# Modulation and gate matmuls moved from unit 0's first turn into the last turns of the attention

## The chip, the cores and the metric

The kernel runs on the 8 cores of one Trainium2 chip. Each core computes one of the 8 sequences, with the same program and the same weights, and the cores don't talk to each other. The metric is the device time of one execution in microseconds, that of the slowest core. A core has a TensorE (PE, matmuls into PSUM), a VectorE (DVE), a ScalarE (ACT), a GpSimd (POOL) and a SyncE (SP), which issues most of the DMA transfers. Each engine takes its instructions in order and waits on semaphores.

## The reference, cut to what matters

One layer with adaptive normalisation: six vectors are made from a condition `c`, and scale, shift and gate an attention (a gated delta rule with 16 key heads and 32 value heads) and a mixture of 16 experts.

```python
mod = (_silu(L0_c) @ L0_wmod).reshape(L0_c.shape[0], 6, 1, -1)
sa, ca, ga, sb, cb, gb = (mod[:, 0], mod[:, 1], mod[:, 2], mod[:, 3], mod[:, 4], mod[:, 5])
ga = (2 * (ga >= 0) - 1) * jnp.maximum(jnp.abs(ga), 0.25)
gb = (2 * (gb >= 0) - 1) * jnp.maximum(jnp.abs(gb), 0.25)
h = _layernorm(x, axis=-1) * (1 + ca) + sa
x = x + ga * _L0_attn_ref(h, ...)
h = _layernorm(x, axis=-1) * (1 + cb) + sb
x = x + gb * _L0_ffn_ref(h, ...)
```

The attention starts from `sa` and `ca`. The other four vectors (`ga`, `gb`, `sb`, `cb`) are wanted only where the attention ends and later.

## The kernel before, in words

`start_phase` loads the constants and the first third of the modulation weights (`wmod`), computes `sa` and `ca`, normalises x and turns it. Its SP program also issues the load of the other two thirds (`wmod_rest`, 1 MB, L147). `attention_phase` follows, then `experts_phase`; between two phases all engines meet.

The attention works in 8 units of two key heads (four value heads). The order of each engine's work is written out by hand in a loop over turns (`for i in TURNS`), in which `at(i - d, stage)` does a stage of unit i - d, so that a turn holds pieces of up to four units, interleaved. TensorE's loop stands at L597, ScalarE's at L796, GpSimd's at L900, VectorE's at L1093. ScalarE counts turns three later and VectorE two later than TensorE, for the same unit. Of a unit, TensorE first projects k, q, z0, v0, z1 and v1, turns the keys to and fro (Kt, Kback), and multiplies keys and queries (`gram`, L454); VectorE multiplies these by decays (`key_products`, `query_products`), GpSimd adds the identity, and the unit lower triangular system of 128 tokens is inverted in six levels of doubling block size (`level`, `update`). Then come the solve with two steps of refinement (`solve`, `residual`), the state handed from the first 128 tokens to the second (`state`, L521, `read_state`), outputs, their normalisation (ScalarE's squares, GpSimd's power and product), their transpose (`turn_outputs`), the gating by silu(z) (`gate_outputs`, L1029) and the output projection (`project_outputs`, L554), which adds up all units in one PSUM bank, `yacc`. At the end VectorE multiplies `yacc` by the gate `ga` and adds it to x (L1143, L1146).

PSUM has eight banks. Bank 0 holds the decay rows (`ab`, `tok`), then the gate rows, then `yacc`. The other seven are cyclic, each with a list of steps that use it in turn (`BANK_ORDER`); `wait_filled`, `wait_emptied` and `wait_free` count these uses.

What is to be moved is done in turn 1, the first turn in which unit 0 is worked on in full and no older unit is there. TensorE does `modulate()` (8 matmuls of one column, L584) into the bank of `S` and `spread_gates()` (4 matmuls of 256 columns, L593) into bank 0, between `spread_decay(0, 1)` and `gram(0, 0)`. VectorE does `take_modulation()` and `take_gates()` (L1048 to L1062) between `first_level` and the convolution of v0 of unit 0; the last instruction clears `yacc`. `state(0)` waits for the modulation to be taken.

The buffer `late` holds `wmod_rest` first; later it is the third buffer of the values V and of silu(z), which units 2 and 5 use.

SP's program in the attention (L381 to L412) is a loop as well: for each n it waits until the projections of unit n - 2 have been taken, then loads the weights of unit n, or for n = 8 and 9 four tiles of expert weights into the place of unit n - 2's; then it waits for an output projection and loads the output weights of unit n - 2.

Of the kernel before, what the change touches and what calls it, by code (L numbers as in the profile page):

```python
# [12 lines left out]
SEQS, T, P = 8, 256, 128  # L13
# [95 lines left out]
def start_phase(nc, k, ins):  # L109
# [6 lines left out]
    with ExitStack() as ctx:  # L116
# [19 lines left out]
        @block.sync  # L136
        def _(sp):
            sp.dma_start(cT[:], ins["cT"]).then_inc(c_in, 16)
            sp.dma_start(k.alog[:], ins["alog"]).then_inc(alog_in, 16)
            sp.dma_start(wmod[:], ins["wmod"]).then_inc(wmod_in, 16)  # L140
            sp.dma_start(k.ident[:], ins["ident"]).then_inc(ident_in, 16)

            sp.dma_start(k.W[0][:].rearrange("p b n -> p (b n)"), ins["wh"][0]).then_inc(k.w_loaded[0], 16)
            for dst, src in consts:
                sp.dma_start(dst[:], src).then_inc(const_in, 16)

            sp.dma_start(k.wmod_rest, ins["wmod_rest"]).then_inc(k.wmod_rest_in, 16)  # L147
            sp.wait_ge(const_in, 16 * len(consts))
# [73 lines left out]
def attention_phase(nc, k, ins):  # L222
# [6 lines left out]
    with ExitStack() as ctx:  # L229
# [63 lines left out]
        rate = k.rate  # L293
        size, sign = (buffer[:, 4:8, :].rearrange("p (w a) t -> p w (a t)", w=2) for buffer in (Y, On))

# [4 lines left out]
        tok = ps[:, 0, T:T + CHUNKS * 3 * NV].rearrange("p (t n) -> p t n", t=CHUNKS)  # L300
        gate_rows = ps[:, 0, :].rearrange("p (w n) -> p w n", w=2)
        place = {b: 1 + i for i, b in enumerate(BANK_ORDER)}

        def bank(step):
            return ps[:, place[STEP[step][0]], :]


        assert BANK_ORDER["P1"][0] == "S"
        mod2 = bank("S")[:, 0:4]

# [42 lines left out]
        def at(n, stage, *args):  # L353

            if 0 <= n < UNITS:
                stage(n, *args)
# [24 lines left out]
        def _(sp):  # L381
# [9 lines left out]
            for n in range(2, UNITS + 2):  # L391
                if n < UNITS:
                    for step in PROJECTIONS:
                        wait_emptied(sp, step, n - 2)
                    load(n)
                if n >= UNITS:

                    for step in PROJECTIONS:
                        wait_emptied(sp, step, n - 2)
                    for r in range((n - UNITS) * F_PER_W, (n - UNITS + 1) * F_PER_W):  # L400
                        sp.dma_start(k.F[r], ins["fw"][r]).then_inc(k.f_early[n - UNITS], 16)
                if n == UNITS:
                    sp.dma_start(k.Ft[:], ins["fwt"]).then_inc(k.tail_loaded, 16)
                    sp.dma_start(k.F2t[:], ins["w2t"]).then_inc(k.tail_loaded, 16)
                    sp.dma_start(k.esel[:], ins["esel"]).then_inc(k.tail_loaded, 16)
                if n >= 4:
                    sp.wait_ge(projected, n - 3)
                    load_wo(n - 2)
# [5 lines left out]
        def _(pe):  # L414
# [106 lines left out]
            def state(n):  # L521
                if n == 0:
                    pe.wait_ge(mod_taken, 1)
                pe.wait_ge(ey_ready, n + 1)
# [53 lines left out]

            def modulate():

                pe.wait_ge(k.wmod_rest_in, 16)
                for i, m in enumerate(range(6, 10)):
                    for h in range(KH):
                        last = pe.matmul(mod2[:, i:i + 1], k.wmod_rest[:, h, (m - 4) * P:(m - 3) * P],  # L584
                                         k.scT[:, h:h + 1], start=(h == 0), stop=(h == KH - 1))
                last.then_inc(mod2_ready, 1)

            def spread_gates():

                pe.wait_ge(tokw_ready, 1)  # L590
                for w, m in ((0, 4), (1, 10)):
                    for h in range(KH):
                        last = pe.matmul(gate_rows[:, w, :], k.scT[:, h:h + 1].broadcast_to([P, P]),  # L593
                                         k.wmod_rest[:, h, (m - 4) * P:(m - 2) * P], start=(h == 0), stop=(h == KH - 1))
                last.then_inc(gates_ready, 1)

            for i in TURNS:  # L597
# [20 lines left out]
                at(i - 3, solve, 1, 1)  # L618
                if i == 1:
                    modulate()  # L620
                    spread_gates()
                at(i - 1, gram, 0)
                at(i - 2, update, 32, 1)
                at(i - 2, update, 32, 0)
                at(i - 3, residual, 2, 1)
                at(i - 1, gram, 1)
                at(i - 2, level, 64, 1)
                at(i - 2, level, 64, 0)
                at(i - 1, project, "v0", 0)
                at(i - 1, project, "v0", 1)  # L630
                at(i - 3, solve, 2, 1)
                at(i - 1, project, "z1", 0)
                at(i - 2, update, 64, 0)
                at(i - 2, update, 64, 1)
                at(i - 1, project, "z1", 1)
                at(i - 3, outputs, 1)
                at(i - 1, start_inverse, 1)
                at(i - 2, solve, 0, 0)
# [3 lines left out]
                at(i - 1, level, 2, 1)  # L642
                at(i - 1, level, 2, 0)
                at(i - 2, residual, 1, 0)
                at(i - 1, turn, "V0t")
                at(i - 1, update, 2, 1)
                at(i - 4, project_outputs, 1, 1)
                at(i - 2, solve, 1, 0)
                at(i - 1, update, 2, 0)
                at(i, project, "k", 0)  # L650
                at(i - 2, residual, 2, 0)
                at(i, project, "k", 1)
                at(i - 1, level, 4, 0)
                at(i - 3, turn_outputs, 0)
                at(i - 1, level, 4, 1)
                at(i - 1, turn, "V1t")
                at(i - 2, solve, 2, 0)
                at(i - 1, update, 4, 0)
                at(i - 3, turn_outputs, 1)
# [5 lines left out]
                at(i - 1, level, 8, 0)  # L665
                at(i - 2, state)
                at(i, project, "q", 0)
                at(i - 1, level, 8, 1)
# [248 lines left out]
        def _(dve):  # L917
# [123 lines left out]
            def take_decays():  # L1041
                dve.wait_ge(rows_turned, 1)
                dve.tensor_copy(k.tokw[:], tok).then_inc(tokw_ready, 1)

            def take_modulation():
# [5 lines left out]
            def take_gates():  # L1051

                dve.wait_ge(gates_ready, 1)
                dve.tensor_copy(k.gates[:], gate_rows).then_inc(gate_step, 1)
# [6 lines left out]
                dve.scalar_tensor_tensor(k.gates[:], sign, -1.0, size, ALU.add, ALU.mult).then_inc(gate_step, 1)  # L1061
                dve.memset(yacc, 0.0).then_inc(y_zeroed, 1)  # L1062

# [29 lines left out]
            for i in TURNS:  # L1093
# [23 lines left out]
                at(i - 3, first_level, 1)  # L1117
                if i == 3:
                    take_modulation()
                    take_gates()  # L1120
                at(i - 3, convolve, "v0", 1)
# [8 lines left out]
                at(i - 3, convolve, "v1", 3)  # L1130
                at(i - 4, take_residual, 2, 0)
                at(i - 3, level, 4, 0)
                at(i - 5, gate_outputs, 0)
# [518 lines left out]
```

## Time and profile before

| what | value |
|---|---|
| time, median of 3 runs (lowest, highest) | 422.05 us (420.31, 422.14) |
| span of the profiled execution, slowest core | 423.9 us |
| spans of the 8 cores | 413.9 to 423.9 us |
| TensorE busy, matmul and weight load | 361.5 us (85%), 330.2 us (78%) |
| VectorE, ScalarE, GpSimd busy | 300.0, 262.9, 210.2 us |
| load of `wmod_rest` | 1024 KB, 8.3 us from issue to landing |
| first phase, attention, experts (core 1) | to 16 us, to 342 us, to 424 us |

The profile is that of one execution, on its slowest core; the page gives its span and no time beside it, and the median of the runs is 1.85 us below that span. A timeline row has the start in us, the time in us that the merged instructions take from the first start to the last end, the engine, the line of the kernel, the operation, output and inputs, the shapes, the count, and in brackets the engine's idle time ahead of it with what ended it. A matmul of float32 is recorded as two instructions. TensorE has two clock levels here, 1.2 and 2.4 GHz; the row PEclk gives the granted share in tenths.

### The profile page before, as it was taken

To read this page: it belongs to the slowest core of one execution; us is meant where nothing else is said; L and a number is where in the kernel's file an instruction comes from. 1 tells how busy PE (TensorE), PEld (TensorE's weight loads), DVE (VectorE), ACT (ScalarE), POOL (GpSimd) and SP (SyncE) were. 2 spreads that over 40 slices of the span, in tenths; PEclk is the share of its full clock that TensorE was granted. 3 is DMA by queue.
4 is the path that set the end of the run, shared out by engine and by line. 5 is a ranking of instruction groups with operands and counts; after the bars stand their busy time and mean duration, and the time that the engine had idled before them with its cause. 6 is when DMAs were issued, how large, how long until landed. Compare 5 with 4: busy or idle time off the path is not lost. (4 is left out here: it accounts for less than half of the span.)

```text
span 423.9 us, 9095 instructions; the slowest of 8 cores (413.9 to 423.9 us)
## 1 busy us (share of the span) xinstructions
PE 361.5 (85%) x3342; PEld 330.2 (78%) x3342; DVE 300.0 (71%) x633; ACT 262.9 (62%) x700; POOL 210.2 (50%) x188
## 2 busy tenths in 40 slices
PE   2517948799999999999999999999877529999996
PEld 2406848688899999999999999997766419989995
DVE  4565397599799699699699799796332157576855
ACT  2534036578887787787787787786725135465553
POOL 0313154365476476476477467453111152678743
PEclk9965586899999999999999999999999677888887
DMA  8830004004004005006006009106010059300000
GB/s 211 274 131 0 2 0 152 0 2 152 2 3 152 2 17 186 2 11 192 2 4 200 2 2 248 32 2 199 3 49 0 2 161 306 130 0 2 0 2 25
DMA packets 8395, 30.31 MB, mean 72 GB/s; under 512 B 1888, under 2 KB 2624, under 8 KB 7200
## 3 DMA queue, kind: packets, MB, share of 16 engines
q1 hardware_dynamic: 8064, 29.22, 22.8%
q8 instruction: 27, 0.44, 0.4%
q10 hardware_dynamic: 288, 0.52, 0.4%
q14 instruction: 16, 0.13, 0.1%
HBM read 29.47 MB, written 0.26 MB: 70 GB/s over the span
## 5 line engine op out<-in xcount | busy, mean ns | idle before, releaser
L866 POOL TENSOR_TENSOR Wl<-W,Wh 128x512 fp32r<-128x512 f32 x47 | 61.3, 1313 | 33.0 <-ACT Wh L685 33.0
L423 PE MATMUL ps<-hh,Wh 128*128 128x256 f32 x192 | 64.1, 334 | 8.2 <-DVE E L950 4.3
L874 POOL TENSOR_TENSOR U<-Araw,ident 128x512 f16<-128x512 f32 (+1 forms) x32 | 40.6, 1282 | 43.4 <-DVE Araw L969 43.4
L424 PE MATMUL ps<-hl,Wh 128*128 128x256 f32 x192 | 57.2, 298 | 0.0
L425 PE MATMUL ps<-hh,Wl 128*128 128x256 f32 x192 | 57.0, 297 | 0.0
L740 ACT ACTIVATE XZ<-ps 128x512 f16<-128x512 f32 x80 | 47.6, 602 | 8.1 <-PE ps L494 8.1
L423 PEld LDWEIGHTS ps<-hh,Wh 128*128 128x128 f32 x192 | 39.4, 205 | 11.2 <-issue 10.9
L928 DVE SCALAR_TENSOR_TENSOR rawv<-ps,W,rawv 128x255 f32<-128x255 f32 (+2 forms) x96 | 41.5, 474 | 0.9
L992 DVE TENSOR_TENSOR N<-ps,mlev 128x256 f16<-128x256 f32 x96 | 38.5, 417 | 5.1 <-PE ps L481 5.0
L748 ACT ACTIVATE Y<-ps 128x512 f32<-128x512 f32 x48 | 28.9, 601 | 20.0 <-PE ps L512 16.1
L424 PEld LDWEIGHTS ps<-hl,Wh 128*128 128x128 f32 x192 | 39.8, 207 | 0.3
L425 PEld LDWEIGHTS ps<-hh,Wl 128*128 128x128 f32 x192 | 39.7, 207 | 0.0
L469 PE MATMUL ps<-Y,U 128*128 128x128 f32 x256 | 35.3, 281 | 3.4 <-issue 3.4
L888 POOL TENSOR_TENSOR oscale<-omean,half 128x4 f32<-128x4 f32 x16 | 17.3, 1081 | 40.8 <-ACT omean L780 40.8
L950 DVE TENSOR_TENSOR_SCAN E<-ps,diagb 128x512 f32<-128x512 f32 x16 | 19.5, 1221 | 22.5 <-PE ps L450 20.3
L562 PE MATMUL ps<-WO,gated 128*128 128x256 f32 x128 | 35.4, 405 | 0.0
L469 PEld LDWEIGHTS ps<-Y,U 128*128 128x128 f32 x256 | 31.6, 191 | 4.6 <-issue 4.2
L1276 PE MATMUL ps_ffn<-hh,Fh 128*128 128x256 f32 x96 | 30.7, 320 | 0.0
L1278 PE MATMUL ps_ffn<-hh,Fl 128*128 128x256 f32 x96 | 29.6, 309 | 0.0
L1277 PE MATMUL ps_ffn<-hl,Fh 128*128 128x256 f32 x96 | 29.6, 309 | 0.0
L685 ACT ACTIVATE Wh<-W 128x512 fp32r<-128x512 f32 x47 | 28.8, 632 | 1.0 <-PEq L116 1.0
L481 PE MATMUL ps<-XZ,U 128*128 128x64 f16 x384 | 24.8, 195 | 1.4 <-ACT XZ L740 1.4
(222 smaller groups left out, 1039.3 us busy)
## 6 DMA issues: line engine op xcount, KB each, us to landing
W<-in_wh SPq DMA_DIRECT2D x8, 1552.0 KB, 8.4
F_rest<-in_fw SPq DMA_DIRECT2D x16, 384.0 KB, 9.8
WO<-in_wo SPq DMA_DIRECT2D x8, 512.0 KB, 3.8
W<-in_fw SPq DMA_DIRECT2D x8, 384.0 KB, 5.3
late<-in_wmod_rest SPq DMA_DIRECT2D x1, 1024.0 KB, 8.3
esel<-in_esel SPq DMA_DIRECT2D x1, 528.0 KB, 9.5
wmod<-in_wmod SPq DMA_DIRECT2D x1, 512.0 KB, 5.9
x<-in_x ACTq DMA_DIRECT2D x1, 256.0 KB, 2.8
```

Of the source, the lines that this page charges most:

```text
L423: pe.matmul(out, Wh[s][:, b, h, :], k.hh[:, h, :], start=(h == 0), stop=False)
L424: pe.matmul(out, Wh[s][:, b, h, :], k.hl[:, h, :], start=False, stop=False)
L425: last = pe.matmul(out, Wl[s][:, b, h, :], k.hh[:, h, :], start=False, stop=(h == KH - 1))
L469: last = pe.matmul(bank(step)[:, q * P:(q + 1) * P], left(q), right(q), start=True, stop=True)
L562: last = pe.matmul(yacc[:, c, :], gated[:, v, j * P:(j + 1) * P], of(WO, n)[:, b, v, :], start=False, stop=True, skip_group_check=True)
L740: ins = act.activation(both, bank(step).rearrange("p (w j b) -> p w j b", w=2, b=b), ACT.Copy)
L866: pool.tensor_tensor(Wl[s][:], projection_weights(n, step), Wh[s][:].bitcast(fp32), ALU.subtract) \
L874: pool.tensor_tensor(out[:, 4 * c:4 * c + 4, :], Araw[:, c].rearrange("p b v t -> p (b v) t"), k.ident[:].unsqueeze(1).broadcast_to([P, 4, ...
L928: last = dve.scalar_tensor_tensor(out[:, b, back:T], src[:, b, 0:T - back], of(W, n)[:, b, tap:tap + 1], out[:, b, back:T], ALU.mult, ALU.add)
L992: empties(dve.tensor_tensor(half(N[b][:], b, g, 0), columns(bank(step)[:, 0:256], b), mask, ALU.mult), step)
L1276: pe.matmul(up_bank(s, w), high, hh[:, h, :], start=(h == 0), stop=False)
L1277: pe.matmul(up_bank(s, w), high, hl[:, h, :], start=False, stop=False)
```

## The change

The load of `wmod_rest` goes from the start phase into SP's loop, at n = 9, behind waits for the last uses of `late` by unit 5. TensorE's `modulate` and `spread_gates` take an index and do one matmul at a time; the calls are spread over turns 9 and 10 (`UNITS` is 8), and the results go to the banks of `k` and of `dec0`, which no unit needs any more. VectorE's `take_gates` and `take_modulation` go to its turn 12, between `second_outputs` and `gate_outputs` of unit 7, and use `diagb` as scratch; the clearing of `yacc` goes into `take_decays`, ahead of VectorE's loop. The wait of `state(0)` and the two of `spread_gates` on the token rows go.

```diff
-            sp.dma_start(k.wmod_rest, ins["wmod_rest"]).then_inc(k.wmod_rest_in, 16)
             sp.wait_ge(const_in, 16 * len(consts))
...
-        size, sign = (buffer[:, 4:8, :].rearrange("p (w a) t -> p w (a t)", w=2) for buffer in (Y, On))
+        size, sign = (diagb[:, v].rearrange("p w a t -> p w (a t)") for v in (0, 1))
...
-        assert BANK_ORDER["P1"][0] == "S"
-        mod2 = bank("S")[:, 0:4]
+        mod2 = bank("k")[:, 0:4]
+        gate_rows = bank("dec0").rearrange("p (w n) -> p w n", w=2)
...
+                if n == UNITS + 1:
+                    wait_emptied(sp, "KS", UNITS - 3)
+                    wait_emptied(sp, "Ot0", UNITS - 3)
+                    wait_emptied(sp, "Ot1", UNITS - 3)
+                    sp.dma_start(k.wmod_rest, ins["wmod_rest"]).then_inc(k.wmod_rest_in, 16)
                 if n >= UNITS:
...
             def state(n):
-                if n == 0:
-                    pe.wait_ge(mod_taken, 1)
...
+            def modulate(i, h):
+
+                if (i, h) == (0, 0):
+                    pe.wait_ge(k.wmod_rest_in, 16)
+                    wait_free(pe, "k", UNITS)
+                m = 6 + i
+                last = pe.matmul(mod2[:, i:i + 1], k.wmod_rest[:, h, (m - 4) * P:(m - 3) * P],
+                                 k.scT[:, h:h + 1], start=(h == 0), stop=(h == KH - 1))
+                if (i, h) == (3, KH - 1):
+                    last.then_inc(mod2_ready, 1)
+
+            def spread_gates(w, h):
+
+                if (w, h) == (0, 0):
+                    pe.wait_ge(k.wmod_rest_in, 16)
+                    wait_free(pe, "dec0", UNITS)
+                m = (4, 10)[w]
+                last = pe.matmul(gate_rows[:, w, :], k.scT[:, h:h + 1].broadcast_to([P, P]),
+                                 k.wmod_rest[:, h, (m - 4) * P:(m - 2) * P], start=(h == 0), stop=(h == KH - 1))
+                if (w, h) == (1, KH - 1):
+                    last.then_inc(gates_ready, 1)
...
                 at(i - 3, solve, 1, 1)
-                if i == 1:
-                    modulate()
-                    spread_gates()
+                if i == UNITS + 2:
+                    spread_gates(0, 0)
                 at(i - 1, gram, 0)
...
                 at(i - 3, residual, 2, 1)
+                if i == UNITS + 2:
+                    spread_gates(0, 1)
...
                 at(i - 3, solve, 2, 1)
+                if i == UNITS + 2:
+                    spread_gates(1, 0)
...
                 at(i - 3, outputs, 1)
+                if i == UNITS + 2:
+                    spread_gates(1, 1)
...
+                if i == UNITS + 1:
+                    modulate(0, 0)
                 at(i - 2, residual, 1, 0)
...
                 at(i - 4, project_outputs, 1, 1)
+                if i == UNITS + 2:
+                    modulate(2, 1)
+                    modulate(3, 0)
+                    modulate(3, 1)
                 at(i - 2, solve, 1, 0)
...
+                if i == UNITS + 1:
+                    modulate(0, 1)
                 at(i - 2, residual, 2, 0)
...
+                if i == UNITS + 1:
+                    modulate(1, 0)
                 at(i - 2, solve, 2, 0)
+                if i == UNITS + 1:
+                    modulate(1, 1)
...
                 at(i - 2, state)
+                if i == UNITS + 1:
+                    modulate(2, 0)
...
                 dve.tensor_copy(k.tokw[:], tok).then_inc(tokw_ready, 1)
+                dve.wait_ge(tokw_ready, 1)
+                dve.memset(yacc, 0.0).then_inc(y_zeroed, 1)
...
             def take_gates():
 
+                wait_emptied(dve, "dec1", UNITS - 1)
                 dve.wait_ge(gates_ready, 1)
...
-                dve.memset(yacc, 0.0).then_inc(y_zeroed, 1)
...
-                if i == 3:
-                    take_modulation()
-                    take_gates()
                 at(i - 3, convolve, "v0", 1)
...
                 at(i - 4, take_residual, 2, 0)
+                if i == UNITS + 4:
+                    take_gates()
+                    take_modulation()
```

## Rows read from the trace of the kernel before

**Rows 1.** The page: span, and granted TensorE clock in 40 slices of 10.6 us.

```profile
span 423.9 us, 9095 instructions; the slowest of 8 cores (413.9 to 423.9 us)
...
PEclk9965586899999999999999999999999677888887
```

**Rows 2.** Timeline of TensorE, core 1, 36 to 64 us.

```profile
38.31 0.42 PE L424 MATMUL ps<-hl,Wh 128*128 128x256 f32 x1
...
40.45 0.41 PE L425 MATMUL ps<-hh,Wl 128*128 128x256 f32 x1
...
42.02 3.41 PE L584 MATMUL ps<-scT,late 128*128 128x1 f32 x16
45.29 3.76 PE L593 MATMUL ps<-late,scT 128*128 128x256 f32 x8
48.85 2.90 PE L462 MATMUL ps<-KQ 128*128 128x256 f32 x8
...
52.42 0.28 PE L424 MATMUL ps<-hl,Wh 128*128 128x256 f32 x1
...
55.06 0.28 PE L425 MATMUL ps<-hh,Wl 128*128 128x256 f32 x1
...
63.03 1.09 PE L439 MATMUL ps<-ident,rawv 128*128 128x128 f32 x4 [4.83 <-DVE rawv L928]
```

**Rows 3.** Timeline of VectorE, core 1, 24 to 66 us.

```profile
29.95 1.22 DVE L950 TENSOR_TENSOR_SCAN E<-ps,diagb 128x512 f32<-128x512 f32 x1 [2.16 <-POOL diagb L852]
...
50.80 0.69 DVE L969 TENSOR_TENSOR Araw<-ps,E 128x508 f32<-128x508 f32 x1 [7.04 <-PE ps L462]
...
55.72 0.15 DVE L1048 COPY modT<-ps 128x2 f32<-128x2 f32 x1
...
59.89 0.48 DVE L1062 MEMSET ps<- 128x512 f32 x1
60.29 2.60 DVE L928 SCALAR_TENSOR_TENSOR rawv<-ps,W,rawv 128x255 f32<-128x255 f32 x6
```

**Rows 4.** Timeline of ScalarE, core 1, the same stretch.

```profile
41.75 0.60 ACT L705 ACTIVATE KQ<-ps 128x512 f32<-128x512 f32 x1 [0.26 <-PE ps L439]
```

**Rows 5.** Timeline of TensorE on core 4, 40 to 60 us.

```profile
43.20 1.97 PE L593 MATMUL ps<-late,scT 128*128 128x256 f32 x8
45.01 1.89 PE L462 MATMUL ps<-KQ 128*128 128x256 f32 x8
...
58.31 1.09 PE L439 MATMUL ps<-ident,rawv 128*128 128x128 f32 x4 [4.82 <-DVE rawv L928]
```

**Rows 6.** One line's instructions (durations, first, last start): L527, L1143; core 1 before core 4.

```profile
L527 PE MATMUL ps<-EY,Ktok x32: 379/379/463, 99.3 to 315.2; 128*128 128x256 f32 x32
...
L527 PE MATMUL ps<-EY,Ktok x32: 379/379/463, 92.7 to 308.8; 128*128 128x256 f32 x32
...
L1143 DVE TENSOR_TENSOR On<-ps,gates x1: 692/692/692, 340.1 to 340.1; 128x512 f32<-128x512 f32 x1
...
L1143 DVE TENSOR_TENSOR On<-ps,gates x1: 692/692/692, 334.1 to 334.1; 128x512 f32<-128x512 f32 x1
```

**Rows 7.** Timeline of TensorE, core 1, 290 to 342 us.

```profile
307.23 1.13 PE L469 MATMUL ps<-Y,U 128*128 128x128 f32 x8 [0.73 <-issue]
...
323.61 1.13 PE L469 MATMUL ps<-Y,U 128*128 128x128 f32 x8 [0.73 <-issue]
...
332.44 1.09 PE L551 MATMUL ps<-ident,On 128*128 128x128 f32 x4 [3.81 <-POOL On L894]
```

**Rows 8.** Timeline of VectorE, core 1, the same stretch.

```profile
290.57 0.74 DVE L1033 SCALAR_TENSOR_TENSOR gated<-ps,nw,late 128x512 f32<-128x512 f32 x1
...
333.56 0.75 DVE L1033 SCALAR_TENSOR_TENSOR gated<-ps,nw,silz 128x512 f32<-128x512 f32 x1 [5.07 <-PE ps L551]
```

**Rows 9.** Timeline of SP's issues, core 1; the page's DMA issues (KB each, us to landing).

```profile
287.82 1.76 SPq L401 DMA_DIRECT2D W<-in_fw  x4
...
late<-in_wmod_rest SPq DMA_DIRECT2D x1, 1024.0 KB, 8.3
```

More of the change, by code:

```diff
@@ L300, in attention_phase @@
         tok = ps[:, 0, T:T + CHUNKS * 3 * NV].rearrange("p (t n) -> p t n", t=CHUNKS)
-        gate_rows = ps[:, 0, :].rearrange("p (w n) -> p w n", w=2)
         place = {b: 1 + i for i, b in enumerate(BANK_ORDER)}
@@ L305, in bank @@
             return ps[:, place[STEP[step][0]], :]
-        assert BANK_ORDER["P1"][0] == "S"
-        mod2 = bank("S")[:, 0:4]
+        assert BANK_ORDER["A0"][0] == "k" and BANK_ORDER["A1"][0] == "dec0"
+        mod2 = bank("k")[:, 0:4]
+        gate_rows = bank("dec0").rearrange("p (w n) -> p w n", w=2)
         filled = {b: sem(f"filled_{b}") for b in BANK_ORDER}
@@ L577, in turn_decays @@
                 last.then_inc(rows_turned, 1)
[L579 to L595, printed above, removed]
+            def modulate(i, h):
[16 more added lines that the diff above has]
+                    last.then_inc(gates_ready, 1)
             for i in TURNS:
```

## The prediction

> **What bounds the kernel now.** I read the page's span and its row of granted clock first, then the timelines by engine of the stretch that the change empties (24 to 66 us) and of the stretch that it fills (290 to 342 us), then the same instructions on another core. The span is 423.9 us. In the row of clock the reader is to see three low places: 21 to 53 us, 64 to 74 us and from 328 us on [rows 1]. Between 85 and 328 us TensorE stands at its full level and, as the kernel's order is fixed, every stage follows the one before at a fixed distance; the first turn of unit 0 is a chain of waits in which nothing else can be done, because no older unit is there to fill the gaps.
>
> In that chain the two groups that the change removes stand on the path. TensorE does the modulation matmuls from 42.02 us and the gate matmuls until 48.85 us, when the Gram matmuls start [rows 2]. VectorE, which needs them, has waited 7.04 us in front of its first product at 50.80 us. Later VectorE does the modulation and gate arithmetic from 55.72 us until the convolution of v0 starts at 60.29 us [rows 3], and TensorE, which needs the convolved v0 for a transpose, sits idle 4.83 us until 63.03 us [rows 2]. So both removed blocks end a wait of the other engine.
>
> Whether a shift of the start reaches the end can be read from two cores of the same execution. On core 1 the first state matmul (unit 0) starts at 99.3 us and the residual addition that ends the attention at 340.1 us, on core 4 at 92.7 and 334.1 us [rows 6]: 240.8 and 241.4 us between them. Core 4 is 6.6 us ahead at the one place and 6.0 us at the other, so what is won before the first state is kept.
>
> **Step 1, TensorE's block leaves turn 1.** 16 and 8 records, 42.02 to 48.85 us, 6.83 us. What is late next is ScalarE's copy of the transposed keys, 41.75 + 0.60 = 42.35 us [rows 4], which the Gram matmuls wait for; with some 0.15 us for the semaphore they start at 42.5 us, so 48.85 - 42.5 = 6.35 us go. VectorE is no new bound: it has been idle since 50.80 - 7.04 = 43.76 us, and its first product follows the Gram start by 1.95 us, which is 44.45 us.
>
> **Step 2, VectorE's block leaves turn 1.** From 55.72 to 60.29 us, 4.57 us. v0's convolution then follows directly on the first inverse level, and the transpose of v0 on that: 63.03 - 6.35 - 4.57 = 52.1 us. TensorE is done with the work ahead at 63.03 - 4.83 = 58.20 us, now 51.85 us, so it isn't late either, if its clock is what it was. The shift at the transpose is then 10.9 us.
>
> **Step 3, the clock in between.** Before, the projections of v0 and z1 ran at the full level: 22 steps between 52.42 and 55.06 us, 0.120 us each, against 0.214 us at the half level (10 steps from 38.31 to 40.45 us) [rows 2]. They will now start some 6.4 us sooner, while on core 1 the half level lasted through the eight Gram records (2.90 us against 1.89 on core 4 [rows 5]). If the 24 records of v0 and z1 run at the half level, that is 24 x 0.094 = 2.3 us, the transpose is at 54.1 us and the shift there 8.9 us; if v1's 12 as well, 3.4 us and 7.8 us. On the other side, the idle 4.83 us, after which the transpose took 1.09 us at the half level, goes. From that transpose to the first state core 1 needs 99.3 - 63.03 = 36.3 us and core 4, which had better clock in the stretch, 92.7 - 58.31 = 34.4 us [rows 5, 6]; so up to 1.9 us more can be won. The bounds at the first state are 7.8 us (half level for all, nothing back) and 10.9 + 1.9 = 12.8 us. I take 8.9 + 1.9 = 10.8 us: the half level for v0 and z1, as the rows just ahead of them have it on core 1, and no fall after it, as the long idle time is gone.
>
> The Trainium skill (TensorE: Matmul & The Clock Gate, Part 1) says that the throttled clock is the default state and that activity releases it. By that rule the change has a price of its own: it takes activity away right before the projections, and they would all run at half rate, which is the low bound above. This trace agrees as far as the clock stays low through the sparse first 50 us and is low again after each long idle time.
>
> **Step 4, what is put ahead.** The clearing of the output accumulator (0.48 us [rows 3]) moves in front of the first scan. That scan waited 2.16 us for GpSimd's diagonal, so it costs nothing; without that cover it costs 0.48 us. The load of 1 MB leaves SP's queue at the start; it was the last of that phase, so what stands ahead of it lands no sooner, and the loads behind it (unit 1's weights) are wanted only after turn 1's projections. Nothing, and no more than SP's issue of under half a microsecond on the good side.
>
> **Step 5, TensorE's single instructions at the end.** Eight modulation matmuls cost 3.41 / 8 = 0.43 us each at the half level and by halving about 0.22 at the full one; four gate matmuls 3.76 / 4 = 0.94 and (core 4) 1.97 / 4 = 0.49 us [rows 2, 5]. In turns 9 and 10 the clock is full until 328 us [rows 1], and each stands in front of an instruction that waits for a copy by another engine: the idle time in front of the residuals of unit 7 is 0.73 us in each [rows 7]. 0.22 or 0.49 us fits. The last gate matmul and three of modulation (0.49 + 0.66 = 1.15 us) fall into the 3.81 us before the last transposes. Behind each in TensorE's queue stands the rest of the turn, so a misfit is paid. Bounds: all nine in narrow gaps (5 x 0.22 + 4 x 0.49, about 3 us) on the path, or a gain of about 1.1 us, if the shorter idle time keeps the clock up and the two last groups of transposes (1.09 us each) take half. I take 0.3 us lost, since the gaps are wider than the pieces.
>
> **Step 6, VectorE's block at the end.** From the first copy to the memset it takes 59.89 - 55.72 = 4.17 us. It comes into the 5.07 us in which VectorE waits for the last transposes, until 333.56 us [rows 8]. It fits with 0.9 us left; behind it in VectorE's queue stand the gating of unit 7 and thus the end of the attention. Nothing; without the cover, up to 4.2 us.
>
> **Step 7, the load.** SP issues it when the outputs of unit 5 have been gated, at 290.57 + 0.74 = 291.3 us [rows 8]; at 8.3 us it lands at 299.6 us. It is wanted just ahead of the residual at 307.23 us, where the idle time begins at 306.5 us: 6.9 us to spare. The four expert tiles behind it in SP's queue go from 287.82 us [rows 9] to 291.7 us and are read after the attention; the last output weights wait for later work anyway. Nothing.
>
> **Sum.** 10.8 - 0.3 = 10.5 us. Against the profiled execution: 423.9 - 10.5 = 413.4 us. The page gives no time for it beside the span, and the timed runs lie a little under that span (median 422.05, 1.85 us less), so I take the 10.5 us off the median: 411.5 us.
>
> **Rivals.**
> - The clock stays at half through all of turn 1 and nothing comes back later: 7.8 - 0.3 = 7.5 us, 414.5 us. For it: core 1's 2.90 us Gram, and a start that begins from an idle level. Against it: the stretch is denser than before.
> - The clock is full from the Gram matmuls on and stays so: 12.8 us, and some of the 1.1 us at the end, 409 us or a little less. For it: core 4 had it so from 43 us on. Against it: the slowest core sets the time, and eight cores seldom all have the better clock.
> - Only one of the two blocks counts, since ScalarE's or GpSimd's work in turn 1 holds the next step: 4.6 to 6.4 us, 415.7 to 417.5 us. Against it: 4.83 us of idle time ahead of one transpose, put down to VectorE alone.
> - The other side: the load is late, and TensorE, which takes its work in order, stands in turn 9 with all of unit 7 behind it. It lands 8.3 us after its issue and is wanted 15.2 us after it; what it takes beyond that is paid in full, and from 15.2 + 10.5 = 25.7 us on the kernel is slower than before. At 30 us it would be 422.05 + 4.3 = 426.4 us. For it: it shares the queue with four tiles behind it and with seven other cores that load at the same time. Against it: its 8.3 us were measured with all of the first weights ahead of it in the queue.
>
> **How the numbers follow.** My forecast (9.0 to 12.3 us less, 409.8 to 413.0 us) has 0.58, the low clock 0.20, the full clock 0.13, one block alone 0.05, the late load 0.04, of which 0.03 is slower than before. The range 407.8 to 415.5 us leaves out the last two and the far end of the full clock. A difference under 0.5% (2.1 us) can't be told from none here: faster 0.95, same 0.02, slower 0.03.
>
> **What would show it.** In turn 1, Gram at about 42.5 us and the transpose of v0 between 52 and 55 us with little idle time in front: steps 1 to 3. The time from the first state to the residual addition at 241 us again, or up to 1 us more: steps 5 and 6. The load landing ahead of its matmul: step 7. A VectorE wait for the gate matmuls of over half a microsecond, an idle TensorE in turn 9 with the load as its releaser, or a distance of 245 us or more would make me wrong, as would a Gram start later than 44 us.

## The result, and the profile after

The changed kernel takes 408.98 us (median of 407.96 to 409.15), the kernel before in the same set 421.96 us: a ratio of 0.969, 95% interval 0.967 to 0.972, or 13.0 us less. In a second set it was 408.87 us and 0.970 (0.968 to 0.972). The forecast was 411.5 us; the gain is 2.5 us larger than predicted, and nearest to the rival "full clock" (409 us or a little less).

The page of the changed kernel, in the two rows that answer to [rows 1]:

```profile
span 407.2 us, 9098 instructions; the slowest of 8 cores (404.0 to 407.2 us)
...
PEclk9976997999999999999999999999999686999999
```

The two spans are 16.7 us apart and the times only 13.0. The profiled execution of before had a lower clock on one die in its last stage, the experts (granted share 0.78 to 0.79 on cores 0 to 3 between 345 and 415 us, 0.94 to 0.96 on the others): on core 1 the time from the residual addition to the end is 423.9 - 340.1 = 83.8 us [rows 1, 6], after it is 407.2 - 327.2 = 80.0 us. What remains is the attention, where the residual addition went from 340.1 to 327.2 us: 12.9 us, close to the timed gain. So everything is read up to that addition.

Turn 1 of the changed kernel on its slowest core, number 4: first TensorE, then VectorE and ScalarE. Columns are start, duration, engine and line, and in brackets the idle time ahead and what ended it. The lines answer to [rows 2 to 4]; L427, L428 and L429 are the projections, L466 Gram, L443 the transposes.

```profile
41.30 0.94 PE L443 MATMUL ps<-ident,Ktok 128*128 128x128 f32 x4
42.28 0.38 PE L454 MATMUL ps<-dsplit,dsel 96*128 96x256 bf16 x2
43.02 2.15 PE L466 MATMUL ps<-KQ 128*128 128x256 f32 x8 [0.36 <-ACT KQ L730]
45.59 0.36 PE L427 MATMUL ps<-hh,Wh 128*128 128x256 f32 x1 [0.42 <-DVE PT L1002]
45.79 0.28 PE L428 MATMUL ps<-hl,Wh 128*128 128x256 f32 x1
45.91 0.28 PE L429 MATMUL ps<-hh,Wl 128*128 128x256 f32 x1
...
51.17 0.41 PE L485 MATMUL ps<-XZ,U 128*128 128x64 f16 x8
51.91 0.63 PE L443 MATMUL ps<-ident,rawv 128*128 128x128 f32 x4 [0.33 <-DVE rawv L953]
```

```profile
30.59 1.22 DVE L975 TENSOR_TENSOR_SCAN E<-ps,diagb 128x512 f32<-128x512 f32 x1 [1.50 <-POOL diagb L877]
...
42.70 1.22 DVE L975 TENSOR_TENSOR_SCAN E<-ps,diagb 128x512 f32<-128x512 f32 x1 [3.25 <-PE ps L454]
...
44.16 0.69 DVE L994 TENSOR_TENSOR Araw<-ps,E 128x508 f32<-128x508 f32 x1
...
46.55 2.61 DVE L1009 TENSOR_TENSOR XZ<-U,m 128x512 f16<-128x512 f16 x2
49.09 2.67 DVE L953 SCALAR_TENSOR_TENSOR rawv<-ps,W,rawv 128x255 f32<-128x255 f32 x6
```

```profile
42.28 0.60 ACT L730 ACTIVATE KQ<-ps 128x512 f32<-128x512 f32 x1
```

Both holes of [rows 2, 3] are closed. Gram now waits 0.36 us, for ScalarE's copy of the keys (42.28 + 0.60 = 42.88 us). Ahead of its first product (L994) VectorE has no idle time at all, where it had 7.04 us; ahead of the transpose of v0 TensorE has 0.33 us in place of 4.83. The projections run at the full level (2.4 GHz; the half level is 1.2 GHz) from the second record on (0.28 us each, 0.12 us apart), and the transpose takes 0.63 us where it took 1.09.

The end of the attention, TensorE and then VectorE, answering to [rows 7, 8]; L587 are modulation, L598 gate matmuls:

```profile
309.28 0.65 PE L598 MATMUL ps<-late,scT 128*128 128x256 f32 x2
310.18 1.13 PE L473 MATMUL ps<-Y,U 128*128 128x128 f32 x8 [0.25 <-issue]
...
315.47 0.72 PE L587 MATMUL ps<-scT,late 128*128 128x1 f32 x6
319.01 1.09 PE L553 MATMUL ps<-ident,On 128*128 128x128 f32 x4 [2.82 <-issue]
321.03 1.08 PE L553 MATMUL ps<-ident,On 128*128 128x128 f32 x4 [0.94 <-DVE gated L1058]
321.91 5.29 PE L564 MATMUL ps<-WO,gated 128*128 128x256 f32 x16
```

```profile
314.98 0.68 DVE L1082 COPY gates<-ps 128x512 f32<-128x512 f32 x1
...
317.22 0.69 DVE L1089 SCALAR_TENSOR_TENSOR gates<-diagb 128x512 f32<-128x512 f32 x1
...
317.90 0.15 DVE L1076 TENSOR_SCALAR modT<-ps 128x2 f32<-128x2 f32 x1
320.13 0.75 DVE L1058 SCALAR_TENSOR_TENSOR gated<-ps,nw,silz 128x512 f32<-128x512 f32 x1 [2.08 <-PE ps L553]
...
327.25 0.69 DVE L1170 TENSOR_TENSOR On<-ps,gates 128x512 f32<-128x512 f32 x1 [4.34 <-PE ps L564]
```

The gate matmuls narrow the gap ahead of a residual from 0.73 to 0.25 us and don't fill it; VectorE's block runs from 314.98 to 318.05 us and leaves 2.08 us of its gap. The load, by the rows of SP's issues and of the page's DMA issues (KB, us to landing):

```profile
277.99 0.35 SPq L399 DMA_DIRECT2D late<-in_wmod_rest  x1
```

```profile
late<-in_wmod_rest SPq DMA_DIRECT2D x1, 1024.0 KB, 6.3
```

It lands at 278.0 + 6.3 = 284.3 us; the first modulation matmul stands at 292.9 us.

Put beside [rows 2, 3, 6], slowest core against slowest core:

| stretch | before, core 1 | after, core 4 | gain | predicted |
|---|---|---|---|---|
| first scan's start | 29.95 | 30.59 | -0.6 | 0 |
| scan to Gram | 18.90 | 12.43 | 6.5 | 6.35 |
| Gram to transpose of v0 | 14.18 | 8.89 | 5.3 | 8.9 - 6.35 = 2.6 |
| transpose of v0 to first state | 36.3 | 34.0 | 2.3 | 1.9 |
| first state to residual addition | 240.8 | 241.3 | -0.5 | -0.3 |
| all | 340.1 | 327.2 | 12.9 | 10.5 |

The last two stretches come from the first starts of these two rows, which answer to [rows 6]:

```profile
L529 PE MATMUL ps<-EY,Ktok x32: 379/379/463, 85.9 to 301.8; 128*128 128x256 f32 x32
```

```profile
L1170 DVE TENSOR_TENSOR On<-ps,gates x1: 692/692/692, 327.2 to 327.2; 128x512 f32<-128x512 f32 x1
```

On all eight cores the first state starts at 82.8 to 86.1 us; before it was 92.7 to 99.3 us.

The difference in the first scan is no cost of the moved clearing: VectorE still waits 1.50 us there for GpSimd's diagonal, and the scan starts anywhere from 29.4 to 30.7 us on the eight cores before and from 29.9 to 30.7 us after.

### The profile page after: what moved, and what is told of

It reads as the page before. It is cut to its first block and busy times, and to the rows that moved or that the text cites. A ratio compares the mean times of both kernels' runs of the same rounds, so it can differ in the third digit from the quotient of the medians.

```text
span 407.2 us, 9098 instructions; the slowest of 8 cores (404.0 to 407.2 us)
## 1 busy us (share of the span) xinstructions
PE 349.9 (86%) x3342; PEld 319.4 (78%) x3342; DVE 297.5 (73%) x633; ACT 262.9 (65%) x700; POOL 211.4 (52%) x188
## 5 line engine op out<-in xcount | busy, mean ns | idle before, releaser
L427 PE MATMUL ps<-hh,Wh 128*128 128x256 f32 x192 | 63.2, 329 | 8.8 <-DVE E L975 4.3
L429 PE MATMUL ps<-hh,Wl 128*128 128x256 f32 x192 | 56.4, 294 | 0.0
L428 PE MATMUL ps<-hl,Wh 128*128 128x256 f32 x192 | 56.4, 294 | 0.0
L427 PEld LDWEIGHTS ps<-hh,Wh 128*128 128x128 f32 x192 | 38.7, 201 | 11.6 <-issue 11.3
L428 PEld LDWEIGHTS ps<-hl,Wh 128*128 128x128 f32 x192 | 39.0, 203 | 0.3
L429 PEld LDWEIGHTS ps<-hh,Wl 128*128 128x128 f32 x192 | 38.8, 202 | 0.0
L1303 PE MATMUL ps_ffn<-hh,Fh 128*128 128x256 f32 x96 | 28.9, 301 | 0.0
L1304 PE MATMUL ps_ffn<-hl,Fh 128*128 128x256 f32 x96 | 27.9, 291 | 0.0
L1305 PE MATMUL ps_ffn<-hh,Fl 128*128 128x256 f32 x96 | 27.8, 290 | 0.0
L498 PE MATMUL ps<-XZ,N 128*128 128x64 f16 x384 | 25.8, 194 | 0.0
```

The lines of the kernel that those rows point to most:

```text
L427: pe.matmul(out, Wh[s][:, b, h, :], k.hh[:, h, :], start=(h == 0), stop=False)
L428: pe.matmul(out, Wh[s][:, b, h, :], k.hl[:, h, :], start=False, stop=False)
L429: last = pe.matmul(out, Wl[s][:, b, h, :], k.hh[:, h, :], start=False, stop=(h == KH - 1))
L1303: pe.matmul(up_bank(s, w), high, hh[:, h, :], start=(h == 0), stop=False)
L1304: pe.matmul(up_bank(s, w), high, hl[:, h, :], start=False, stop=False)
```

## The experiments

The edits are shortened: `...`, and a word or comment in place of arguments, stand for what is left out. A ratio is that to the kernel before in the same set of runs. Differences in us are between medians and mostly across sets; between sets the median of the changed kernel was 408.98 and 408.87 us, that of the kernel before 421.2 to 422.1 us, so a difference of less than a microsecond across sets says little. "By the ratios" is the difference to the changed kernel's 0.9693, as a share of the time before.

**TensorE's block back.** The matmuls return to turn 1, on data that is there at that time; their results are not used, and the moved work stays at the end.

```
 # turn 1, ahead of at(i - 1, gram, 0)
+for m in range(4):
+    for h in range(KH):
+        pe.matmul(bank("S")[:, m:m + 1], k.hT[:, h, 0:P], k.scT[:, h:h + 1], ...)
+for w in (0, 1):
+    for h in range(KH):
+        pe.matmul(bank("S")[:, 256 * w:256 * w + 256], k.scT[:, h:h + 1].broadcast_to([P, P]), k.hT[:, h, :], ...)
```

> The changed kernel, with a block of the same twelve matmuls (eight of one column, four of 256) put back in turn 1 ahead of the Gram matmuls; they read data that is there and write a bank that nothing reads, and VectorE has nothing to do for them. My theory (each block of turn 1 was on the path, each with its own price): Gram waits for 6.8 us of matmuls at the half level in place of 0.3 us of idle time, so +6.4 us, 415 to 416 us; a little less on a core whose clock is full there. Rival (the blocks hid each other, so that one alone costs little): under 412 us. Rival (the gain came from the start's load or from the end): 409 us.

Measured: 414.68 us, ratio 0.983 (0.982 to 0.985): 5.7 us of the gain go. On the slowest core, TensorE's timeline:

```profile
42.50 3.41 PE L630 MATMUL ps<-scT,hT 128*128 128x1 f32 x16
45.78 3.76 PE L634 MATMUL ps<-hT,scT 128*128 128x256 f32 x8
49.33 2.85 PE L466 MATMUL ps<-KQ 128*128 128x256 f32 x8
...
59.05 0.63 PE L443 MATMUL ps<-ident,rawv 128*128 128x128 f32 x4 [0.33 <-DVE rawv L962]
```

Gram starts 6.3 us later than in the changed kernel. So the block costs its whole duration there. The cores differ: on four of them (0, 4, 6, 7) both groups took these 3.41 and 3.76 us, the half level; on cores 1, 2 and 5 the level rose within the one-column group (1.95 to 2.02 us) and the gate matmuls took 1.97 us; on core 3 the one-column group took 1.84 us and the gate matmuls behind it 2.98 us. On core 1 the first state stands at 86.1 us against 92.2 us here: the timed cost is that of the cores at the half level.

**VectorE's block back.** The same for VectorE: five instructions of the same shapes on free buffers, and the clearing.

```
 # turn 3, ahead of the convolution of v0
+dve.tensor_copy(k.modT[:, 6:8], ...); dve.tensor_scalar(k.modT[:, 8:10], ...)
+dve.tensor_copy(k.gates[:], yacc)
+dve.scalar_tensor_tensor(size0, ...); dve.tensor_scalar(sign0, ...); dve.tensor_scalar(size0, ...)
+dve.scalar_tensor_tensor(k.gates[:], sign0, -1.0, size0, ALU.add, ALU.mult)
+dve.memset(yacc, 0.0)
```

> The changed kernel, with VectorE's block of the same instructions put back between the first inverse level and the convolution of v0 of unit 0, on data that is there; its result is overwritten later. My theory: +4.3 us for the block (4.57 less the 0.33 us that TensorE still waits for v0), and, as TensorE's idle time of some 4.8 us is back with it and its clock falls there, 2 us more: 415 to 416 us, with the transpose of v0 at the half level (about 1.1 us) in the trace. Rival (the block's price is its own time, the clock plays no part): 413.3 us. Rival (hidden): 409 us.

Measured: 415.09 us, ratio 0.984 (0.983 to 0.986): 6.1 us of the gain go, more than the block's 4.6 us (48.44 to 53.08 us). VectorE and then TensorE on the slowest core:

```profile
48.44 0.15 DVE L1093 COPY modT<-ps 128x2 f32<-128x2 f32 x1
...
50.81 1.69 DVE L1102 SCALAR_TENSOR_TENSOR gates<-On,Y 128x512 f32<-128x512 f32 x1
...
53.08 2.60 DVE L953 SCALAR_TENSOR_TENSOR rawv<-ps,W,rawv 128x255 f32<-128x255 f32 x6
```

```profile
42.38 2.08 PE L466 MATMUL ps<-KQ 128*128 128x256 f32 x8 [0.43 <-ACT KQ L730]
...
55.83 1.09 PE L443 MATMUL ps<-ident,rawv 128*128 128x128 f32 x4 [4.90 <-DVE rawv L953]
```

The idle time is back, and behind it the transpose at 1.09 us, the half level (0.77 to 0.86 us on three other cores, between the two levels). Counted from the first scan, the transpose of v0 comes 4.6 us later than in the changed kernel; from it to the first state it is 36.0 us against 34.0, and on all cores 34.1 to 36.3 us against 31.9 to 34.3. The first state comes at 89.7 to 92.2 us on the cores. So this wait of TensorE costs itself and some of the clock after it.

**Both back.** The two edits together.

> The changed kernel with both blocks put back in turn 1, and the moved work still done in the last turns. My theory: the whole difference lies in turn 1, so this is as slow as the kernel before, 421 to 423 us. Rival (a part of the 13 us is from the load that left the start or from the end of the attention): 3 us or more below it, 419 us or less.

Measured: 421.09 us, ratio 0.999 (0.998 to 1.001). The kernel is as slow as before although the moved work is still done late, so, within that interval, the whole gain lies in the two blocks of turn 1. One by one they give back 0.0140 and 0.0149 of the time before, together 0.0300: they add up, within the intervals.

**No work at the end.** The twelve matmuls and VectorE's arithmetic on them are left out, and constants stand in for gates and modulation. The load stays.

```
+dve.memset(k.modT[:, 6:10], 1.0); dve.memset(k.gates[:], 0.5)     # at the start
-    modulate(...), spread_gates(...)                               # all twelve calls
-    take_gates(); take_modulation()
```

> The changed kernel without the twelve matmuls and without VectorE's arithmetic on them; gates and modulation are set to constants at the start, and the load stays. My theory: the moved work is hidden entirely at its new place, so 409 us again, within 0.5 us. Rival (it costs something there, by misfits in the gaps): 406 to 408 us. Rival (it helps, by keeping TensorE's clock): 410 us or more.

Measured: 408.86 us, ratio 0.969 (0.967 to 0.971), within 0.1 us of the changed kernel. From the first state to the residual addition its cores need 240.9 to 242.4 us, those of the changed kernel 240.5 to 241.4. At its new place the work is free, within the error (the interval is 0.7 us wide to each side), and the 0.5 us of the table is spread among cores.

**One-column matmuls alone.** Of the first experiment only the eight modulation matmuls, which make sixteen records.

> The changed kernel with only the eight one-column matmuls put back in turn 1 ahead of the Gram matmuls (without the four of 256 columns); nothing reads their result. Theory A (a block costs its own duration, less the 0.3 us of idle time that it fills): 3.4 us at the half level, so +3.1 us, 412 us, and the projections of v0 and z1 at the full level as in the changed kernel. Theory B (one-column matmuls hold TensorE's clock down, and that is why the projections came faster than I had forecast once they were gone): Gram and the projections of v0 and z1 at the half level behind them, 2 to 3 us more, 414 to 415 us.

Measured: 410.87 us, ratio 0.976 (0.974 to 0.978), 1.9 us above the changed kernel by the medians, 2.8 us by the ratios. Neither number was met, but the trace shows a part of theory B's mechanism. On core 0, and alike on six others, TensorE has:

```profile
42.14 3.41 PE L630 MATMUL ps<-scT,hT 128*128 128x1 f32 x16
45.41 3.76 PE L466 MATMUL ps<-KQ 128*128 128x256 f32 x8
48.93 0.55 PE L427 MATMUL ps<-hh,Wh 128*128 128x256 f32 x1
```

With nothing but the one-column block in front, all of Gram runs at the half level, 3.76 us against 2.15 to 2.78 us on the cores of the changed kernel. Of the projections behind it only the first three records are still at that level; theory B had all of them there. The transpose of v0 is then at 55.82 us, 3.9 us later than above, the first state at 87.7 us only 1.8 us later. The other 2.1 us are won back in between, by the clock: the changed kernel falls to the half level once more after a wait of 1.01 us, and this one does not. First the changed kernel's core 4, then core 0 of this one, at the projections of the next unit:

```profile
58.35 0.36 PE L427 MATMUL ps<-hh,Wh 128*128 128x256 f32 x1 [1.01 <-DVE E L975]
...
60.64 0.41 PE L427 MATMUL ps<-hh,Wh 128*128 128x256 f32 x1
...
67.98 1.06 PE L443 MATMUL ps<-ident,Ktok 128*128 128x128 f32 x4
```

```profile
63.71 0.28 PE L428 MATMUL ps<-hl,Wh 128*128 128x256 f32 x1
...
65.24 0.63 PE L443 MATMUL ps<-ident,rawk 128*128 128x128 f32 x4 [0.28 <-DVE rawk L958]
```

So a lower clock at Gram and a better one later came together here, and the sum met neither theory's number. The eighth core shows the same trade the other way round: Gram took 1.97 us, the transpose came at 52.78 us, and from there to the first state it needed 34.3 us where the other seven needed 31.9. What decides whether the level falls after the transpose is open.

**Gate matmuls alone.** The other half of the first experiment's edit: four matmuls, eight records.

> Only the eight gate matmuls (128 x 256, whose moving operand is 256 columns wide) are put back into turn 1, their result unused; the sixteen one-column ones stay away. Theory A (TensorE's time alone, the level as it was): 3.76 us at the half level come back, 412 us. Theory C (wide matmuls keep the engine at work, one-column ones don't, whatever their busy time): the level rises within the gate matmuls or at their end, they take 2.8 us or less and the Gram matmuls run at the full level (1.9 us, against 2.15 to 2.78 us in the changed kernel and 3.76 us behind the one-column ones), so that 2 to 3 us come back, 410.3 to 411.3 us. Against C: gate matmuls of 3.7 us with Gram at 2.5 us or more.

Measured: 411.19 us, ratio 0.976 (0.974 to 0.978), 2.3 us above the changed kernel in the same set (408.87 us). TensorE on the slowest core:

```profile
42.60 2.73 PE L630 MATMUL ps<-hT,scT 128*128 128x256 f32 x8
45.17 1.89 PE L466 MATMUL ps<-KQ 128*128 128x256 f32 x8
```

On all eight cores the gate block takes 1.89 to 2.89 us, not 3.76, and Gram 1.89 us. So the level rises within this block when the one-column block is not ahead of it. In the trace the pieces don't simply add up: behind the one-column block the same gate matmuls took 3.76 us on four cores of the first experiment. In time that isn't clear of the error: apart the two parts cost 1.9 and 2.3 us by the medians, 4.2 together, and 5.7 in one piece, but by the ratios 0.0067 and 0.0066, together 0.0133, against 0.0140.

**Filling at the start.** Matmuls whose result is not used, in TensorE's waits of turns 0 and 1.

```
+def warm(count):
+    for _ in range(count):
+        pe.matmul(bank("Xt0")[:, 0:T], k.hh[:, 0, 0:P], k.hh[:, 0, :], start=True, stop=True)
+warm(16) ahead of the decays, warm(8) behind them, warm(13) ahead of q in turn 0, warm(11) ahead of z0 in turn 1
```

> The changed kernel with filling matmuls (256 columns, their result read by nobody) in TensorE's four long waits of turns 0 and 1 (before the decay transpose, the first decay spread, the projection of q and that of z0), as many as fit there at the half level. If the clock level of the start is a cost of its own: q, z0, the key transposes and Gram run at the full level and Gram starts 1 to 2 us sooner, 406 to 407.5 us. Rival (the start is set by the other engines' work between, so TensorE's level doesn't matter): 409 us. Rival (the filling delays what waits behind it): 410 us or more.

Measured: 407.07 us, ratio 0.967 (0.965 to 0.969). Since that is only 1.9 us below the changed kernel's time of another set, both ran once more side by side.

> The changed kernel itself, beside the two that follow, so that its time and theirs stand against the same runs of the kernel before. Its ratio so far is 0.9693 (0.9671 to 0.9716): again 0.967 to 0.972, about 408.3 us. If it comes out 1 us or more below that, the gain of the start's filling matmuls, taken over two sets of runs, was partly a difference between the sets.

> The filling matmuls of the start once more, now in the same set as the changed kernel. If they are worth 1.9 us, as over two sets of runs, 407.1 us against the changed kernel's 408.3 to 409; if it was the sets, within 0.5 us of it.

Measured: 408.87 and 407.12 us, ratios 0.9702 (0.9683 to 0.9721) and 0.9660 (0.9643 to 0.9676): in one set the difference is 1.75 us, and the intervals don't overlap. On core 0 of the first of these runs the transposes of q and k ahead of Gram are at the full level and Gram starts at 39.61 us, 3.4 us sooner than above; on the slowest core the level had fallen again by turn 1 (its eleven fillers took 2.69 us against 1.55) and the first state is at 83.9 us.

**Filling at the end.** The same 20 times behind the last modulation matmul, 10 times behind the attention, 28 times at the start of the experts.

> The changed kernel with filling matmuls where TensorE waits around the end of the attention: 20 ahead of the last transposes, 10 behind the last projection, 28 ahead of the second normalisation's transposes. If the level is a cost: the last transposes take 0.63 us in place of 1.09 each, the 16 output projection records 3.9 in place of 5.3 us, and the first expert matmuls 0.12 in place of 0.21 us each; 3 to 4 us in all, 405 to 406 us. Rival (the experts' start is set by ScalarE's and GpSimd's splits): 2 us, 407 us. Rival (filling runs over): 409 us or more.

Measured: 405.18 us, ratio 0.963 (0.960 to 0.966), 3.8 us below the changed kernel's first median (2.7 us by the ratios). On the slowest cores the time from the first state to the residual addition went from 241.3 to 323.99 - 85.17 = 238.8 us, as the last transposes and the output projection run at the full level, and that from there to the end from 80.0 to 402.9 - 324.0 = 78.9 us. That is 3.6 us.

**Filling at both.**

> The changed kernel with the filling of both places. If the two are independent: the sum of their gains, 402 to 404 us, faster than the changed kernel. Rival (more activity brings a lower granted clock in the dense stretches): less than the larger of the two.

Measured: 403.39 us, ratio 0.958 (0.956 to 0.960), 5.6 us below the changed kernel (4.9 us by the ratios): about the sum of the two, and faster than the kernel before and the changed one. Its row of clock, and the end of the attention on TensorE (slowest core):

```profile
PEclk9988988999999999999999999999999997999999
```

```profile
316.24 0.63 PE L553 MATMUL ps<-ident,On 128*128 128x128 f32 x4 [0.33 <-issue]
317.80 0.63 PE L553 MATMUL ps<-ident,On 128*128 128x128 f32 x4 [0.93 <-DVE gated L1070]
318.27 3.62 PE L564 MATMUL ps<-WO,gated 128*128 128x256 f32 x16
```

The low place that stands in slices 32 and 33 of the changed kernel (6 and 8) is gone, and slice 34 has 7 in place of 6; the last transposes take 0.63 us instead of 1.09 and the output projection 3.62 instead of 5.29.

## Why the prediction was off by 2.5 us

- Step 1, TensorE's block: right. 6.5 us against 6.35 (counted from the first scan, which came 0.6 us later here), and ScalarE's copy is what Gram waits for. It called VectorE no new bound; that is less true than it said, as VectorE's scan now ends in time with Gram and its first product has no idle time ahead. It cost nothing here.
- Step 2, VectorE's block: right. The transpose has 0.33 us of idle time, and the block put back brings 4.90 us.
- Step 3, the clock: the mechanism was weighed, the size was wrong, and this is the miss. It charged 2.3 us for the half level in the projections of v0 and z1, "as the rows just ahead of them have it on core 1", and 2.0 of them entered the sum (10.9 - 8.9). In the trace these projections run at 0.12 us steps; the level rises inside Gram (2.15 us against 2.90 [rows 2]). The other 0.7 us from Gram to the transpose comes with Gram itself: steps 1 and 2 kept the 1.95 us from Gram's start to VectorE's first product, and it is now 44.16 - 43.02 = 1.14 us. After the transpose 2.3 us were won, for which it took 1.9. Of the table's rows these two are 2.7 and 0.4 us better than taken, and the row from scan to Gram 0.1; 0.6 us go off for the later scan and 0.2 in the long stretch. It was also wrong that no fall would follow: after the transpose the level falls between 58 and 68 us on this core, and the stretch was shorter all the same.
- Why the level rose sooner: the prediction took the 2.90 us of Gram as a state of the start which would outlast the removed block. But the removed block was part of what held it there. Behind one-column matmuls alone Gram is at half on seven of eight cores; behind gate matmuls alone it is at the full level on all eight; with neither it rises within Gram on all eight. In none of the three executions is TensorE idle for over 0.4 us between the decay spread ahead and the end of Gram on the cores shown. The one-column block doesn't always do this: on cores 1, 2 and 5 of the first experiment, as on core 4 before (2.17 us, and then [rows 5]), the level rose all the same. What in the one-column instructions makes the difference, these runs don't tell.
- The rule weighed in step 3, that the throttled clock is the default and activity releases it (the Trainium skill, TensorE: Matmul & The Clock Gate, Part 1): the runs agree with it where waits are filled (the last transposes 0.63 against 1.09 us). But from it I had drawn that the change takes activity away. In this stretch it took away the sixteen instructions behind which the clock stayed low. The prediction also reads the clock as low through the first 50 us; its row has 9 in the first two slices [rows 1], to 21 us, though the projections from 18.5 to 20.0 us on core 1 take 0.41 us each there, the half level.
- Steps 4, 6 and 7: right, each at nothing. The clearing is covered by the wait for GpSimd. VectorE's block took 3.07 us, not 4.17, and left 2.08 us. The load is issued at 278.0 us, which is the 291.3 us of the prediction less the shift; it lands in 6.3 us where I took 8.3, and has 8.6 us to spare against 6.9.
- Step 5: 0.3 us lost was expected, and the kernel without the work is no faster. The transposes stayed at the half level, so the gain of its other bound didn't come either.
- The rivals: full clock came nearest in time, by a path that is only in part its own. The level was full from within Gram on, but it did not stay so, and none of the 1.1 us at the end came; that its 409 us fit so closely is partly luck, and the prediction had given no reason why the level should rise sooner. Against it the prediction had said that the slowest core sets the time and eight cores seldom all have the better clock. At the transpose of v0 they all had it (0.63 to 0.64 us on all eight). After it they did not: two cores needed 31.9 us from there to the first state, six 33.1 to 34.3 us, and the slowest core is one of the six. Low clock is out by the projections' 0.28 us records, one block alone by the experiments with either block, the late load by its landing.

## What to carry to other kernels

Work that the end needs and that stands in a start chain, where nothing else can run, costs its full duration there on every engine that waits for it; as single instructions in the short waits of a later, dense stretch it can cost nothing. When such work goes, don't carry the clock of the rows around it over to the new order: ask what ran ahead of the rise, and keep both ends in the sum. Then look at the low places that are left in the row of granted clock: filling them with matmuls that nobody reads gave another 5 to 5.6 us of 409 here.

## What the runs showed of the hardware

- Eight one-column matmuls (sixteen records), back to back, 3.41 us at the half level, were followed by Gram at that level for all its 3.76 us on seven of eight cores; four matmuls of 128x256 (eight records) at the same place were followed by Gram at 1.89 us on all eight.
- The page's row of granted clock can miss a stretch: in the kernel with the one-column matmuls alone the profile gives core 0 a clock of 1.00 for 42 to 49 us, in which the records above are those of the half level; five other cores with the same records have 0.50. Durations of one shape are the safer reading.
- The last instruction of the gate arithmetic (128x512 from two buffers) took 1.69 us in turn 3, in the kernel before and with VectorE's block back, and 0.69 us at the end of the changed kernel, on all eight cores. In turn 3 it starts 0.1 us after a 128x512 product of GpSimd and ends 0.55 us after it; core 3, beside VectorE's 50.81 us above:

```profile
50.69 1.26 POOL L891 TENSOR_TENSOR Wl<-W,Wh 128x512 fp32r<-128x512 f32 x1 [2.46 <-ACT Wh L710]
```

At the end of the changed kernel (317.22 us) GpSimd has no such product beside it, only one of 128x4 from 316.69 us. That points to GpSimd, but the buffers differ as well (Y and On, at the end `diagb`), and no run changes one of the two alone.
